# A hybrid decoder kernel: the split halves of the feed-forward weights, stored once and loaded again in the scan stages

**Profiler page.** One profiled execution on the slowest core, in us unless ns is written; L12 is line 12 of the kernel. 1 busy time (PEld: TensorE's weight loads), 2 busy tenths in 40 slices (PEclk: granted clock), 3 DMA queues, 4 the chain that ended last, 5 costly groups with the idle time before them and its releaser, 6 DMA issues.

```text
span 2961.4 us, 36619 instructions
## 1 busy us (share of the span) xinstructions
PE 2392.7 (81%) x12216; PEld 1868.2 (63%) x12216; DVE 2051.9 (69%) x3145; ACT 1586.4 (54%) x3315; POOL 1214.4 (41%) x1016
## 2 busy tenths in 40 slices
PE   6986989858888848878899799998799998951068
PEld 4344347657777647777777588876688877741056
DVE  3743743668899657989753678874778874598984
ACT  2551641267876237787411466663566663799611
POOL 3022036253334422244465556673556663510081
PEclk9797799979999968999999899999999999965578
DMA  6224213020101120020123111121111121200011
GB/s 215 44 77 117 44 53 90 25 79 19 61 26 29 43 79 15 11 72 26 40 89 89 40 47 45 53 58 47 43 43 54 43 61 46 83 15 0 0 43 36
DMA packets 87842, 155.73 MB, mean 53 GB/s; under 512 B 8840, under 2 KB 17672, under 8 KB 87528
## 3 DMA queue, kind: packets, MB, share of 16 engines
q1 hardware_dynamic: 87656, 153.38, 17.6%
HBM read 138.21 MB, written 14.75 MB: 52 GB/s over the span
## 4 chain that ended last, share of the span: by engine, by line
PE 46%; DVE 18%; ACT 15%; issue 8%; POOL 3%; DVEq 0%; ACTq 0%; POOLq 0%
PE ps L640 40%; ACT tables L1367 5%; PE ps L654 5%; DVE m L1580 2%; DVE m L1606 2%; DVE f_lo L1406 2%; ACT m L1231 2%; DVE m_front L1527 1%; PE ps L779 1%; POOL w_lo L584 1%; ACT m L1210 1%; DVE f_hi L1405 1%; DVE loose L1509 1%; ACT L1231 1%; ACT tables L1200 1%
## 5 line engine op out<-in xcount | busy, mean ns | idle before, releaser
L583 POOL TENSOR_SCALAR w_hi<-w_in 128x512 fp32r<-128x512 f32 x430 | 352.0, 819 | 1219.5 <-PE ps L640 663.9
L584 POOL TENSOR_TENSOR w_lo<-w_in,w_hi 128x512 fp32r<-128x512 f32 x430 | 648.0, 1507 | 35.9
L640 PE MATMUL ps<-hT_hi,w_lo 128*128 128x512 f32 x864 | 364.0, 421 | 29.4 <-DVE a L1451 12.7
L640 PE MATMUL ps<-hT_lo,w_hi 128*128 128x512 f32 x864 | 346.1, 401 | 0.0
L640 PE MATMUL ps<-hT_hi,w_hi 128*128 128x512 f32 x864 | 345.6, 400 | 0.0
L1606 DVE TENSOR_TENSOR_SCAN m<-m,m 128x1028 f32<-128x1028 f32 x128 | 315.1, 2462 | 10.3 <-ACT m L1231 3.1
L640 PEld LDWEIGHTS ps<-m,tables 128*128 128x128 f32 x2048 | 253.3, 196 | 53.6 <-ACT tables L1200 25.6
L640 PE MATMUL ps<-m,tables 128*128 128x128 f32 x2048 | 258.3, 280 | 32.7 <-ACT tables L1200 32.6
L654 PE MATMUL ps<-tables,m 128*128 128x128 f32 x1024 | 144.3, 284 | 100.2 <-DVE m L1606 72.2
L1231 ACT ACTIVATE m<-m_rows,negA 128x256 f32<-128x256 f32 x512 | 217.7, 504 | 0.4
L1200 ACT ACTIVATE tables<-ps 128x512 f32<-128x512 f32 x256 | 139.1, 593 | 142.9 <-PE ps L654 142.9
(11 more groups left out here) (247 smaller groups left out, 5314.0 us busy)
## 6 DMA issues: line engine op xcount, KB each, us to landing
w_in<-units SPq DMA_DIRECT2D x430, 256.0 KB, 2.6
stack_scratch<-a SPq DMA_DIRECT2D x48, 256.0 KB
a<-stack_scratch SPq DMA_DIRECT2D x64, 192.0 KB, 4.5
m<-bc_scratch SPq DMA_DIRECT2D x16, 512.0 KB, 5.4
out<-x_sb SPq DMA_DIRECT2D x2, 1024.0 KB, 4.3
tables<-small SPq DMA_DIRECT2D x1, 1143.0 KB, 10.3
x_sb<-x SPq DMA_DIRECT2D x4, 256.0 KB, 3.5
x_sb<-x SPq DMA_DIRECT2D x1, 1024.0 KB, 7.9
```

Source lines behind the costliest of these rows:

```text
L583: c["did"](nc.gpsimd.tensor_scalar(w_hi[:, r], raw, 1.0, 1.0, ALU.mult, ALU.mult), s["unit_hi"])
L584: c["did"](nc.gpsimd.tensor_tensor(w_lo[:, r], raw, w_hi[:, r].bitcast(F32), ALU.subtract), s["unit_split"])
L640: ins = T.matmul(out, lhsT, rhs, start=start, stop=stop)
```

**Timings so far.**

| | us |
|---|---|
| median of 3 runs | 2974.18 |
| lowest and highest run | 2952.24, 2975.89 |
| the profiled execution | 2963.2 |
| its span in the trace | 2961.4 |

**Task.**

```python
def _L0_ffn_ref(hidden_states, w_gate, b_gate, w_up, b_up, w_down, b_down):   # INTER = 1376
    gate = silu(einsum('bsh,ih->bsi', hidden_states, w_gate) + b_gate)
    up = einsum('bsh,ih->bsi', hidden_states, w_up) + b_up
    return einsum('bsi,hi->bsh', gate * up, w_down) + b_down

def step(state, inp):                                                        # in _L0_attn_b_ref
    dA = exp(dt_t[..., None] * A)
    state = state * dA + (dt_t * u_t)[..., None] * B_t[:, None, :]
    y = einsum('bdn,bn->bd', state, C_t)

x = x + _L0_attn_a_ref(_layernorm(x), ...)
x = x + _L0_ffn_ref(_layernorm(x), w_gate, b_gate, w_up, b_up, w_down, b_down)
x = x + _L0_attn_b_ref(_layernorm(x), ...)
x = x + _L0_ffn_ref(_layernorm(x), w_gate, b_gate, w_up, b_up, w_down, b_down)
```

**Patch.** The 31 units that the scans use (`wanted`) are no longer loaded raw and split there. In the first pass, after POOL has split such a unit (`stored`), SP stores both halves to a new DRAM tensor `halves_d`; in the scans (`direct` units) SP loads both halves straight into the ring slot. POOL skips direct units, raw units are counted by themselves, and the waits follow:

- SP, at raw load n: the two stores of the raw unit n - 4 are issued behind that load, after the store two before has landed (`half_out`).
- POOL, before it overwrites a slot whose unit was stored, also waits until that store has landed.
- SP, at a direct load: waits for all stores (once), for the direct load four before, and until the unit eight before is used.
- TensorE, at a direct unit, waits for `half_in`.

```diff
+    direct = [it[0] == "scan" for it in items for _ in item_units(it)]
+    wanted = sorted({order[u] for u in range(len(order)) if direct[u]})
+    halves_at = {name: k for k, name in enumerate(wanted)}
+    stored = [order[u] in halves_at and order[u] not in order[:u] for u in range(len(order))]
+    raw = [sum(not d for d in direct[:u]) for u in range(len(order) + 1)]
+    raw_units = [u for u in range(len(order)) if not direct[u]]
+    stores = [sum(stored[:u]) for u in range(len(order) + 1)]
+    halves = [sum(direct[:u]) for u in range(len(order) + 1)]
...
+        halves_d = nc.dram_tensor("halves_scratch", (len(wanted), 2, P, 512), F32, kind="Internal").ap()
...
             def load_units(upto):
                 while at["u"] < min(upto, len(order)):
                     u = at["u"]
-                    if u >= RING_IN:
-
-                        sp.wait_ge(s["unit_split"], u - RING_IN + 1)
-                    sp.dma_start(w_in[:, u % RING_IN], units_d[UNIT_AT[order[u]]]).then_inc(unit_in[u % RING_IN], 16)
+                    if direct[u]:
+                        load_halves(u)
+                    else:
+                        load_raw(u)
                     at["u"] += 1
+
+            def load_halves(u):
+                slot, n = u % RING, halves[u]
+                if n == 0:
+                    for r in range(2):
+                        sp.wait_ge(half_out[r], 32 * len(range(r, len(wanted), 2)))
+                if n >= 4:
+                    sp.wait_ge(half_in[n % 4], 32 * (n // 4))
+                sp.wait_ge(s["unit_used"], u - RING + 1)
+                for part, dst in enumerate((w_hi, w_lo)):
+                    sp.dma_start(dst[:, slot].bitcast(F32), halves_d[halves_at[order[u]], part]).then_inc(half_in[n % 4], 16)
+
+            def load_raw(u):
+                n = raw[u]
+                if n >= RING_IN:
+                    sp.wait_ge(s["unit_split"], n - RING_IN + 1)
+                sp.dma_start(w_in[:, n % RING_IN], units_d[UNIT_AT[order[u]]]).then_inc(unit_in[n % RING_IN], 16)
+                ready = raw_units[n - RING_IN]
+                if n >= RING_IN and stored[ready]:
+                    k = stores[ready]
+                    if k >= 2:
+                        sp.wait_ge(half_out[k % 2], 32 * (k // 2))
+                    for part, src in enumerate((w_hi, w_lo)):
+                        sp.dma_start(halves_d[halves_at[order[ready]], part], src[:, ready % RING].bitcast(F32)).then_inc(half_out[k % 2], 16)
...
             def split_units(upto):
                 while at["u"] < min(upto, len(order)):
                     u = at["u"]
-                    raw, r = w_in[:, u % RING_IN], u % RING
-                    pool.wait_ge(unit_in[u % RING_IN], 16 * (u // RING_IN + 1))
+                    at["u"] += 1
+                    if direct[u]:
+                        continue
+                    n = raw[u]
+                    w, r = w_in[:, n % RING_IN], u % RING
+                    pool.wait_ge(unit_in[n % RING_IN], 16 * (n // RING_IN + 1))
                     if u >= RING:
 
                         pool.wait_ge(s["unit_used"], u - RING + 1)
+                        if stored[u - RING]:
+                            k = stores[u - RING]
+                            pool.wait_ge(half_out[k % 2], 32 * (k // 2 + 1))
...
-                pe.wait_ge(s["unit_split"], u + 1)
+                if direct[u]:
+                    pe.wait_ge(half_in[halves[u] % 4], 32 * (halves[u] // 4 + 1))
+                else:
+                    pe.wait_ge(s["unit_split"], raw[u] + 1)
```

More of the change, by code:

```diff
@@ L227 @@
 SEMS = """const_in rope_in small_in bdown_in x_in_0 x_in_1 x_in_2 x_in_3 x_other x_out unit_in_0 unit_in_1 unit_in_2 unit_in_3
-unit_hi unit_split unit_used consts_ready eps_set negA_exp dve_step act_step x_added
+unit_hi unit_split unit_used
+half_out_0 half_out_1 half_in_0 half_in_1 half_in_2 half_in_3 consts_ready eps_set negA_exp dve_step act_step x_added
 ln_stat ln_sqrt ln_rows ln_turned ln_hi ln_lo
@@ L270, in hybrid_layers @@
         unit_in = [s["unit_in_0"], s["unit_in_1"], s["unit_in_2"], s["unit_in_3"]]
+        half_in = [s["half_in_0"], s["half_in_1"], s["half_in_2"], s["half_in_3"]]
+        half_out = [s["half_out_0"], s["half_out_1"]]
         stack_in = [s["a_stack_in_0"], s["a_stack_in_1"], s["a_stack_in_2"], s["a_stack_in_3"]]
@@ L577, in split_units @@
                     u = at["u"]
-                    raw, r = w_in[:, u % RING_IN], u % RING
-                    pool.wait_ge(unit_in[u % RING_IN], 16 * (u // RING_IN + 1))
+                    at["u"] += 1
[4 more added lines that the diff above has]
+                    pool.wait_ge(unit_in[n % RING_IN], 16 * (n // RING_IN + 1))
                     if u >= RING:
                         pool.wait_ge(s["unit_used"], u - RING + 1)
-                    c["did"](nc.gpsimd.tensor_scalar(w_hi[:, r], raw, 1.0, 1.0, ALU.mult, ALU.mult), s["unit_hi"])
-                    c["did"](nc.gpsimd.tensor_tensor(w_lo[:, r], raw, w_hi[:, r].bitcast(F32), ALU.subtract), s["unit_split"])
-                    at["u"] += 1
+                        if stored[u - RING]:
+                            k = stores[u - RING]
+                            pool.wait_ge(half_out[k % 2], 32 * (k // 2 + 1))
+                    c["did"](nc.gpsimd.tensor_scalar(w_hi[:, r], w, 1.0, 1.0, ALU.mult, ALU.mult), s["unit_hi"])
+                    c["did"](nc.gpsimd.tensor_tensor(w_lo[:, r], w, w_hi[:, r].bitcast(F32), ALU.subtract), s["unit_split"])
             for n, it in enumerate(items):
```

**Effect.** Run time went down by 1.0%.

The changed kernel takes 2942.1 us (median; runs from 2938.9 to 2951.2), the kernel before it took 2974.9 beside it (2952.2 to 2989.1). The ratio is 0.990, 95% interval 0.987 to 0.993. In the two profiled executions the span went from 2961.4 to 2940.4 us.

The account below looks back on a forecast made before the run. DVE, busiest in the scans and stretched by POOL's splits, was taken as the bound; 10.0 + 11.9 + 2.5 = 24.4 us off 2963.2 (profiled) or 2974.2 (median) gave 2938.8 or 2949.8, taken as 2945, range 2918 to 2976.

Parts of the forecast that it names:

- The road, DVE stretched by POOL's reads: In the scans, POOL's splits lengthen DVE operations with both inputs in SBUF; the only way POOL's work reaches the time.
- 49.3 us of DVE time: First three quarters of both scans: extra DVE time that can go, 27.2 us in the first and 22.1 in the second.
- the sum was 24.4: Gain on the path: 10.0 us in the first scan, 11.9 in the second, 2.5 in the second's run-up.
- run-up: Before the second scan, a serial chain of DVE operations beside splits: four stretched operations, 2.5 us gained.
- The first five groups, where ACT sets the pace: Start of the first scan: ACT's diagonals set the pace, so shorter DVE operations give nothing there.
- Direct loads 0: In the scans: 8.1 MB more loaded per scan, 24 GB/s over 337 us, hidden; cost taken as nothing.
- Stores 0: First pass: 16 MB of stores covered by POOL's lead; -5 to +10 us, taken 0.
- a lag of 13 us under a lead of 18.9: First pass: at 231 GB/s ten rounds lag 13 us; POOL splits 18.9 us ahead, so PE never feels it.
- No recovery: Rival in the scans: ACT and PE fill the hole, under 10 us come back, about 2968 us; chance 0.17.
- Whole recovery: Rival in the scans: PE's and ACT's waits come from DVE's lateness; 32 to 49 us gained, 2923 us; chance 0.17.
- Late loads: Rival in the scans: PE waits for half_in behind bc loads; gain shrinks to about 10 us, 2964; chance 0.05.
- the throttle: Rival, first pass, 455 to 545 us: stores delay PE; at 150 GB/s net +25 us, about 2999; chance 0.11.

Follow-up runs that it names:

- second traces: Unchanged kernels before and after, each run and profiled once more: after 2940.6 us (ratio 0.988), before 2967.5 us (ratio 1.001 against itself).
- no_scan_split: Kernel before, with POOL leaving out the splits of the 62 scan units, writing two columns of each half instead: 2941.2 us, ratio 0.991.

**Why the prediction was right, point by point.**

**The time.** 2945 us were forecast, 2942.1 measured, inside the range. The line that the chances drew between same and faster, 30 us gained, is not decided: the medians are 32.8 us apart in one comparison and 29.7 in another.

**The road, DVE stretched by POOL's reads: shown.** Three runs hold POOL's work, its reads and its second input apart. Steps that took the gain from DVE's lines and not from POOL's share of the chain were right. Too narrow was the condition that both inputs of DVE's operation lie in SBUF: L1550 has one, and POOL's splits lengthen it too (0.69 us at 1096.05 in before, 0.43 in after).

**49.3 us of DVE time: about right.** The means of L1626 and L1652 fell to 1.20 and 2.30 in the first three quarters as forecast, and stayed stretched in the last (means 1.55 and 2.51 us from 881 to 946 us). DVE's busy time over the span fell by 57.2 us, 8 more than the sum. By durations, 29.6 and 21.9 us of it lie in the first three quarters of the scans, 3.1 between the scans, 1.6 in the last quarters, and the small rest elsewhere; the sum had left out L1550 and L1557 in both scans and L1561 in the first.

**What of it is on the path: the sum was 24.4, the measured is 27.2.** Second scan 11.9 against 11.5, run-up 2.5 against 1.8, first scan 10.0 against 13.9. With the second traces it is up to 15.2 in the second scan and 15.8 in the first, 32.6 in all. The first scan is the term that was sized too small. By the order of its groups, the changed kernel is ahead by 4.4 us at the fourteenth group, 8.1 at the twenty-second, 10.2 at the 38th, 13.8 at the 46th, and stays there to the end. Two stretches of eight groups, from the fourteenth and from the 38th, gave 3.7 and 3.6 us, where the smaller of extra time and PE's wait had been 0.9 in each. Two things were missed in them.

The first is DVE's time. In each stretch PE's idle time fell by 2.1 us (from 5.4 to 3.3), and one wait holds it all: 2.58 us in before, 0.48 after (2.60 and 0.48 in the other). 0.9 is the extra time of the L1606 that this wait ends on, the only piece of DVE there on the chain of before. But two more stretched operations stand before it without a gap, and 0.87, 0.29 and 0.95 make 2.1:
```profile
694.37 1.56 DVE L1556 TENSOR_TENSOR tables<-m_rows,tables 128x512 f32<-128x512 f32 x1
695.96 0.98 DVE L1557 TENSOR_TENSOR m_rows<-m_rows,tables 128x512 f32<-128x512 f32 x1
696.97 3.25 DVE L1606 TENSOR_TENSOR_SCAN m<-m,m 128x1028 f32<-128x1028 f32 x1
```
The chain goes over to ACT there, whose decays were ready at the same moment (696.99), and so doesn't show them.

The second is TensorE's clock. Windows of before, then of after, at the first of these stretches, and PE's order of time there in before:
```profile
698.00:707.00 9.00, 6.63 (x39) 6.14 (x40) 8.80 (x6) 3.20 (x8) 2.15 (x3) 0.81 0.11 31
...
700.37 1.69 PE L654 MATMUL ps<-tables,m 128*128 128x128 f32 x8 [2.58 <-DVE m L1606]
...
702.28 0.63 PE L640 MATMUL ps<-hT_lo,w_hi 128*128 128x512 f32 x1
```
```profile
698.00:707.00 9.00, 8.52 (x63) 7.78 (x62) 8.73 (x8) 5.77 (x15) 0.00 (x0) 1.00 0.37 124
...
702.46 0.40 PE L683 MATMUL ps<-hT_lo,w_hi 128*128 128x512 f32 x1
```
PE waited 2.58 us for the stretched L1606, and behind that wait the granted clock stood at the lower of its two levels, 1.2 GHz (half clock in what follows): a mean of 0.81 over the window, and a matmul of 128x512 takes 0.63 us instead of 0.40. After a wait of 0.48 us in the changed kernel the clock stayed at 2.4 GHz. The same happened at 830 us, after a wait of 2.6. What such a stretch of half clock costs, apart from the wait, the two traces of the changed kernel show. Both have a wait of PE of 2.46 us on ACT at the twelfth group; behind it the clock fell in the first trace and not in the second:
```profile
681.00:687.00 6.00, 4.89 (x23) 4.42 (x24) 3.95 (x3) 4.23 (x11) 0.00 (x0) 0.72 0.00 0
```
```profile
667.00:673.00 6.00, 4.79 (x36) 4.49 (x37) 4.04 (x3) 4.81 (x13) 0.00 (x0) 1.00 0.00 0
```
From the twelfth to the thirteenth group the first trace is 1.6 us slower, at the 29th, where it is the same with a wait of 2.82 us, 1.5, and nowhere else from the sixth group on by more than 0.4. The 18 scans of the nine traces that have no splits beside these groups agree; here is the time from the sixth group to the 49th by what of it was at half clock:

| half clock, us | scans | sixth group to the 49th, us |
|---|---|---|
| 13.7 | 12 | 216.0 to 216.2 |
| 10.2 to 10.5 | 4 | 214.5 to 214.6 |
| 6.8 | 2 | 213.2 |

So a long wait of PE can cost more than its length, but need not: in before, waits of 2.82 us at 774 and 2.83 at 904 left the clock at 2.4 GHz.

From the sixth group to the 49th of the first scan I count 20.4 us of half clock in before (676.8 to 683.6, 700.7 to 704.1, 806.5 to 813.3, 830.4 to 833.8) and 13.7 in after (683.2 to 686.6, 771.9 to 775.3, 802.6 to 809.5). The 6.7 us of difference are worth 3.4 us at most, and 3.0 by the table. Together with the 10.6 us by which PE's waits on DVE fell (15.7 to 5.1) that makes 13.6, where 13.4 were gained between these groups. In the second scan it is 14.0 and 13.7 us of half clock, PE's waits fell by 8.9, and 9.1 were gained: no such term was needed. That the sum in the first scan came as near as 10.0 to the 10.6 us of waits is partly luck, since some of its steps gave more than counted and others less (nothing from the 22nd group to the 34th).

**The first five groups, where ACT sets the pace: right.** The kernel after was 0.4 us ahead at the sixth L1652, after having been 3.5 ahead at the fourth: ACT took it back, as the earlier trace rows had suggested.

**Direct loads 0: right.** Doing without any of them changed nothing (no_scan_split).

**Stores 0: the right outcome from a wrong ceiling.** The ground given was a lag of 13 us under a lead of 18.9. There was no lag, since transfers weren't held at 231 GB/s; that row is of a stretch of 6 us at the very start, and 363 GB/s at a share of 1.01 show that a share near 1 doesn't say what the queues can carry. The sign forecast for the profile, a DMA share near 0.9, came out as 0.79 for the same reason. The rounds of the first pass took 8.94 us, as forecast. The rule of the Trainium skill (DMA: Bandwidth & Descriptors, Bandwidth) that wants 1 MiB or more in a transfer for three quarters of the peak isn't borne out either: the 363 GB/s were moved in pieces of 256 KB, several at a time, and the measurement decides.

**The base.** 2938.8 from the profiled execution, 2949.8 from the median, and 2945 between them; the median measured is 2942.1. The difference of the medians, 32.8 us, is 5.6 us over the 27.2 of the scans; the attention stages alone scatter by more than that from trace to trace, and the other comparisons of the same pair gave 29.7 us (2970.2 less 2940.6). The second traces, with up to 32.6 us in the scans, would cover it. I did not find a part of it that the change causes elsewhere.

**The rivals.** No recovery (under 10 us) is excluded by the 27.2 us of the scans. Whole recovery was said to give 32 to 49 us, 2923 us in the middle. The middle and the upper part are excluded; its lower end is not, since the widest pair of traces gives 32.6. As a mechanism it isn't what happened: in the first three quarters of the scans PE's waits on DVE fell by 10.6 and 8.9 us, but 5.1 are left in each, where whole recovery had them gone, and PE's waits on ACT did not go with them (26.8 us in the first scan before, 27.3 after). Nor did these grow, as the forecast had said they would. Late loads did not show (PE waits for no transfer of a half in either scan), nor did the throttle, for which even doubled stores were too few.

**What to carry to other kernels.**

Read the spread of one instruction's duration before pricing work on an engine that looks idle: POOL held 3% of the chain, and its reads of SBUF cost DVE 57 us, of which 27 to 33 were on the path. Take as gain, stretch by stretch, the smaller of the extra time and of the waits on it; count the extra time over the whole run of operations that ends in the wait, also where the chain has gone over to another engine; and look at the granted clock behind TensorE's long waits. An operand that is derived and used again is worth storing in its derived form when the transfers have room; the profile's share in one short stretch is a poor measure of that room.

**What was not expected of the hardware.**

- DMA: 256 KB transfers of SP, stores and loads mixed, ran at 363 GB/s over 70 us at a share of 1.01, while a shorter stretch at a share of 1.05 had shown 231.
- How much DVE's operations are stretched depends on POOL's number of inputs: by one-input splits 12.9 us of extra time in the first three quarters of a scan, by the pair of one and two inputs 21.2, by writes none (2.299 and 1.202 us). DVE's TENSOR_SCALAR with one input is stretched by writes as well, from 0.43 to 0.74 us at most.
- In scan stages where PE was busy 84% of the time, TensorE's granted clock fell to 1.2 GHz behind single waits of 2.5 to 2.8 us, and behind others of the same length it did not. In two traces of one kernel the same wait (2.46 us) was followed by half clock in the one and not in the other, and the time came out 1.6 us apart.
